# First query weights loaded and folded ahead of the key projection, fewer dummy matmuls, and the input split on three engines

### What is the reference?

```python
# per core: x is 256 x 256; 16 heads, nope 128, rope 64, latent (LORA) 64
q = (x @ Wq.T)                                    # per head 192 = 128 nope + 64 rope
ckv = x @ Wkva.T                                  # 64 latent + 64 rope key
c = rms_norm(ckv[:, :64]) * norm_weight
k_nope, v = split(c @ Wkvb.T)                     # per head 128 + 128
q_pe, k_pe = rope(q_pe), rope(ckv[:, 64:])        # one position's cos and sin for all tokens
attn = softmax(causal((q_full @ k_full.T) * SCALE))
x = layernorm(x + (attn @ v) @ Wo.T)
x = layernorm(x + down(silu(x @ w_gate.T) * (x @ w_up.T)))
```

### Which lines change?

The load of the first pair's weights is put first in the queue, then the input, then the key weights. On TensorE the first fold moves ahead of the key projection, with two dummies between them; queries of pair 0 follow the projection directly, then two dummies, folds 1 and 2 and the key's transposes; queries 0 and fold 2 leave their old places. The dummies behind the projection, nine and five, fall to two and two. The split of the input into parts is cut in two: column block 0 on ScalarE and VectorE, block 1 on GpSimd, with a semaphore for each. The other engines' queues are reordered to match, and the copies of pair 0's transposes stand earlier.

```diff
--- before.py
+++ after.py
@@ -140,8 +140,8 @@
             sem(n) for n in ("row_products", "row_ready", "spread_done", "spread_ready", "k_swapped"))
         ckv_done, ckv_ready, ssq_ready, msq_ready, rms_ready, c_ready = (
             sem(n) for n in ("ckv_done", "ckv_ready", "ssq_ready", "msq_ready", "rms_ready", "c_ready"))
-        kt_done, kt_hi_ready, kt_lo_ready, xt_hi_ready, xt_lo_ready = (
-            sem(n) for n in ("kt_done", "kt_hi_ready", "kt_lo_ready", "xt_hi_ready", "xt_lo_ready"))
+        kt_done, kt_hi_ready, kt_lo_ready = sem("kt_done"), sem("kt_hi_ready"), sem("kt_lo_ready")
+        xt_hi_ready, xt_lo_ready = ([sem(f"{n}{c}") for c in range(NC)] for n in ("xt_hi_ready", "xt_lo_ready"))
         a_done, a_hi_ready, a_lo_ready, pe_hi_ready, pe_lo_ready = (
             sem(n) for n in ("a_done", "a_hi_ready", "a_lo_ready", "pe_hi_ready", "pe_lo_ready"))
         b_done, b_hi_ready, b_lo_ready = sem("b_done"), sem("b_hi_ready"), sem("b_lo_ready")
@@ -230,9 +230,10 @@
                     sp.wait_ge(late_lo_ready, 1)
                 sp.dma_start(ff_raw[:, i % F_SLOTS, :], wff[i]).then_inc(ff_loaded[i], 16)
 
+            load_a(0)
+            sp.dma_start(xt[:, :, :], xt_in).then_inc(xt_loaded, 16)
             sp.dma_start(wkvat[:, :, :], wkva).then_inc(wkva_loaded, 16)
-            sp.dma_start(xt[:, :, :], xt_in).then_inc(xt_loaded, 16)
-            for s in range(A_SLOTS):
+            for s in range(1, A_SLOTS):
                 load_a(s)
             load_b(0)
             load_b(1)
@@ -283,7 +284,6 @@
                 last.then_inc(a_done, 1)
 
             def queries(s):
-                pe.wait_ge(xt_lo_ready, 1)
                 if s >= 2:
                     pe.wait_ge(q_lo_ready, 1 if s == 2 else s)
                 pe.wait_ge(a_lo_ready, s + 1)
@@ -291,6 +291,8 @@
                 for h in range(2):
                     n = 2 * s + h
                     for c in range(NC):
+                        if n == 0:
+                            pe.wait_ge(xt_lo_ready[c], 1)
                         last = three(q_bank(s)[:, h, :], a_hi[:, c, n, :], a_lo[:, c, n, :], xt_hi[:, c, :], xt_lo[:, c, :],
                                      c == 0, c == NC - 1)
                 last.then_inc(q_done, 1)
@@ -386,25 +388,25 @@
             nc.tensor.matmul(spread_ps[:, 0:ROW], ones[:, :], row[:, :], start=True, stop=True)\
                 .then_inc(spread_done, 1)
             keep_busy(5, t_ps[0])
+            fold_a(0)
+            keep_busy(2, t_ps[0])
+            pe.wait_ge(xt_loaded, 16)
             pe.wait_ge(wkva_loaded, 16)
-            pe.wait_ge(xt_loaded, 16)
             for t in range(NT):
                 for c in range(NC):
                     last = nc.tensor.matmul(ckv_ps[:, t * P:(t + 1) * P], xt[:, c, t * P:(t + 1) * P], wkvat[:, c, :],
                                             start=(c == 0), stop=(c == NC - 1))
             last.then_inc(ckv_done, 1)
-            keep_busy(9, t_ps[0])
-            fold_a(0)
-            keep_busy(5, t_ps[0])
+            queries(0)
+            keep_busy(2, t_ps[0])
             fold_a(1)
+            fold_a(2)
             pe.wait_ge(c_ready, 1)
             pe.wait_ge(ident_ready, 1)
             for t in range(NT):
                 last = nc.tensor.transpose(kt_ps[:, t * P:(t + 1) * P], ckv[:, t, :], ident[:, :])
             last.then_inc(kt_done, 1)
-            queries(0)
             queries(1)
-            fold_a(2)
             pe.wait_ge(kt_lo_ready, 1)
             scores(0)
             queries(2)
@@ -540,7 +542,8 @@
 
             act.dma_start(line[:, :], line_in).then_inc(line_loaded, 16)
             act.wait_ge(xt_loaded, 16)
-            copy(xt_hi[:, :, :], xt[:, :, :]).then_inc(xt_hi_ready, 1)
+            copy(xt_hi[:, 0, :], xt[:, 0, :]).then_inc(xt_hi_ready[0], 1)
+            fold_hi(0)
             act.wait_ge(ckv_done, 1)
             for t in range(NT):
                 last = nc.scalar.activation(squares[:, t, :], ckv_ps[:, t * P:t * P + LORA], ACT.Square,
@@ -548,25 +551,25 @@
             last.then_inc(ssq_ready, 1)
             copy(k_raw[:, :, :], ckv_ps[:, 0:NT * P].rearrange("p (t d) -> p t d", t=NT)[:, :, LORA:P])\
                 .then_inc(ckv_ready, 1)
-            fold_hi(0)
+            q_parts(0)
             fold_hi(1)
+            fold_hi(2)
             act.wait_ge(kt_done, 1)
             copy(kt[:, :], kt_ps[:, 0:P])
             copy(kt_hi[:, :], kt_ps[:, 0:S]).then_inc(kt_hi_ready, 1)
-            q_parts(0)
             q_parts(1)
-            fold_hi(2)
             for h in range(2):
                 exps(0, h)
             q_parts(2)
             fold_hi(3)
-            for h in range(2):
-                exps(1, h)
+            exps(1, 0)
             b_high(0)
+            pt_copy(0)
+            exps(1, 1)
 
             for s in range(NP):
-                pt_copy(s)
                 if s >= 1:
+                    pt_copy(s)
                     o_high(s - 1)
                 for j in SPLIT_IN[s]:
                     gate_up_high(j)
@@ -686,10 +689,11 @@
                 last = tt(row[0:1, ROW_SWAP + k * HALF:ROW_SWAP + (k + 1) * HALF], cs_prod[:, HALF:], cs_prod[:, 0:HALF],
                           ALU.subtract)
             last.then_inc(row_ready, 1)
-            dve.wait_ge(xt_hi_ready, 1)
-            low(xt_lo[:, :, :], xt[:, :, :], xt_hi[:, :, :]).then_inc(xt_lo_ready, 1)
             dve.wait_ge(spread_done, 1)
             nc.vector.tensor_copy(spread[:, :], spread_ps[:, 0:ROW]).then_inc(spread_ready, 1)
+            dve.wait_ge(xt_hi_ready[0], 1)
+            low(xt_lo[:, 0, :], xt[:, 0, :], xt_hi[:, 0, :]).then_inc(xt_lo_ready[0], 1)
+            fold_lo(0)
             dve.wait_ge(ssq_ready, 1)
             nc.vector.tensor_scalar(msq[:, :], ssq[:, :], 1.0 / LORA, RMS_EPS, ALU.mult, ALU.add).then_inc(msq_ready, 1)
 
@@ -707,32 +711,34 @@
                 last = stt(ckv[:, t, 0:LORA], ckv_ps[:, t * P:t * P + LORA], rms[:, t:t + 1], spread[:, 0:LORA], ALU.mult,
                            ALU.mult)
             last.then_inc(c_ready, 1)
-            fold_lo(0)
+            q_low(0)
             fold_lo(1)
+            fold_lo(2)
             dve.wait_ge(kt_hi_ready, 1)
             low(kt_lo[:, :], kt_ps[:, 0:S], kt_hi[:, :]).then_inc(kt_lo_ready, 1)
-            q_low(0)
+            maxima(0, 0)
             q_low(1)
-            fold_lo(2)
-            for h in range(2):
-                maxima(0, h)
+            maxima(0, 1)
             for h in range(2):
                 row_reciprocals(0, h)
             q_low(2)
             fold_lo(3)
             for h in range(2):
                 maxima(1, h)
-            for h in range(2):
-                row_reciprocals(1, h)
+            row_reciprocals(1, 0)
+            pt_copy(0)
             b_low(0)
 
             for s in range(NP):
-                pt_copy(s)
+                if s >= 1:
+                    pt_copy(s)
                 if s >= NP - 3:
                     o_low(s - 1)
                 if s + 2 < NP:
-                    for h in range(2):
-                        maxima(s + 2, h)
+                    maxima(s + 2, 0)
+                    if s == 0:
+                        row_reciprocals(1, 1)
+                    maxima(s + 2, 1)
                 if 1 <= s < NP - 3:
                     o_low(s - 1)
                 for j in SPLIT_IN[s]:
@@ -849,10 +855,14 @@
             pool.wait_ge(zeroed, 2)
             nc.gpsimd.affine_select(out=mask[:, P:2 * P], in_=mask[:, P:2 * P], compare_op=ALU.is_ge, fill=MASKED,
                                     base=0, pattern=[[-1, P]], channel_multiplier=1).then_inc(mask_ready, 1)
+            rope_parts(0)
+            pool.wait_ge(xt_loaded, 16)
+            keep(xt_hi[:, 1, :], xt[:, 1, :]).then_inc(xt_hi_ready[1], 1)
+            pool.wait_ge(xt_hi_ready[1], 1)
+            low(xt_lo[:, 1, :], xt[:, 1, :], xt_hi[:, 1, :]).then_inc(xt_lo_ready[1], 1)
             pool.wait_ge(msq_ready, 1)
             pool.wait_ge(mhalf_ready, 1)
             nc.gpsimd.tensor_tensor(rms[:, :], msq[:, :], mhalf[:, :], ALU.pow).then_inc(rms_ready, 1)
-            rope_parts(0)
             rope_parts(1)
             rope_parts(2)
             rope_parts(3)
```

### What does the profiler show before the change?

How to read it: one execution, slowest core, us unless ns; L and a number is a source line. 1 busy time by engine, 2 the same in 40 slices (tenths; PEclk the granted TensorE clock), 3 DMA queues, 4 the chain that set the end, 5 groups by cost and what they waited for, 6 DMA issues and landing times.

```text
span 84.6 us, 1795 instructions; the slowest of 8 cores (83.3 to 84.6 us)
## 1 busy us (share of the span) xinstructions
PE 78.8 (93%) x618; PEld 71.8 (85%) x618; DVE 49.9 (59%) x181; ACT 41.8 (49%) x140; POOL 39.2 (46%) x76
## 2 busy tenths in 40 slices
PE   4999999999999999999999999999999999999800
PEld 4999999997987979989798876879988899999700
DVE  3442642837647967669678797423542657984450
ACT  4223145595689777968969868310113045531000
POOL 5000994070969183390701508972089999000220
PEclk9999999999999999999999999999999999999995
DMA  1969999999878725029150600042000000000011
GB/s 24 232 210 324 278 283 345 259 238 297 288 266 110 243 72 155 0 63 296 52 147 8 225 23 0 0 159 97 0 0 0 0 0 0 8 0 4 0 62 62
DMA packets 3755, 10.21 MB, mean 121 GB/s; under 512 B 417, under 2 KB 802, under 8 KB 3746
## 3 DMA queue, kind: packets, MB, share of 16 engines
q1 hardware_dynamic: 3744, 10.09, 41.0%
q10 hardware_dynamic: 2, 0.00, 0.0%
HBM read 9.83 MB, written 0.26 MB: 119 GB/s over the span
## 4 chain that ended last, share of the span: by engine, by line
PE 76%; ACT 9%; DVE 7%; issue 3%; POOLq 1%; POOL 1%
PE t_ps L270 7%; ACT prob L519 7%; PE t_ps L315 6%; PE a_ps L279 5%; PE o_ps L330 5%; PE b_ps L340 4%; PE q_ps L263 4%; PE q_ps L265 4%; PE q_ps L264 4%; PE s_ps L304 3%; PE s_ps L263 3%; PE s_ps L264 3%; PE s_ps L265 3%; DVE prob L632 2%; PE t_ps L393 2%
## 5 line engine op out<-in xcount | busy, mean ns | idle before, releaser
L820 POOL TENSOR_SCALAR prob<-prob,rrow 128x128 f32<-128x128 f32 (+1 forms) x32 | 13.1, 425 | 21.2 <-DVE rrow L639 21.1
L519 ACT ACTIVATE prob<-prob,nmax 128x128 f32<-128x128 f32 (+1 forms) x32 | 14.2, 444 | 5.4 <-DVE nmax L632 5.4
L632 DVE CUSTOM_DVE_ANT_0 prob<-s_ps,mask 128x128 f32<-128x128 f32 (+1 forms) x32 | 9.6, 353 | 0.2
L808 POOL TENSOR_TENSOR ff_lo<-ff_raw,ff_hi 128x512 fp32r<-128x512 f32 x7 | 9.0, 1286 | 0.6
L839 POOL TENSOR_TENSOR rstd<-vareps,mhalf 128x1 f32<-128x1 f32 x4 | 2.2, 550 | 12.9 <-DVE vareps L663 12.9
L263 PE MATMUL q_ps<-xt_hi,a_hi 128*128 128x256 f32 x28 | 8.0, 287 | 0.0
L265 PE MATMUL q_ps<-xt_hi,a_lo 128*128 128x256 f32 x28 | 7.9, 282 | 0.0
L264 PE MATMUL q_ps<-xt_lo,a_hi 128*128 128x256 f32 x28 | 7.9, 282 | 0.0
L270 PE MATMUL t_ps<-warm 128*128 128x256 f32 x31 | 6.6, 374 | 1.2 <-DVE warm L672 1.2
L279 PE MATMUL a_ps<-wa_raw 128*128 128x64 f32 x56 | 7.0, 268 | 0.0
L315 PE MATMUL t_ps<-ident,prob 128*128 128x128 f32 x48 | 7.0, 282 | 0.0
(11 more groups left out here) (182 smaller groups left out, 231.3 us busy)
## 6 DMA issues: line engine op xcount, KB each, us to landing
wa_raw<-wa_dram SPq DMA_DIRECT2D x8, 448.0 KB, 6.7
ff_raw<-wff_dram SPq DMA_DIRECT2D x6, 512.0 KB, 5.4
wb_raw<-wb_dram SPq DMA_DIRECT2D x8, 320.0 KB, 4.8
xt<-xt_dram SPq DMA_DIRECT2D x1, 256.0 KB, 3.1
out_dram<-y SPq DMA_DIRECT2D x2, 128.0 KB, 2.0
wkvat<-wkva_dram SPq DMA_DIRECT2D x1, 128.0 KB, 2.3
line<-line_dram ACTq DMA_DIRECT2D x1, 0.8 KB
```

The lines of the kernel that those rows point to most:

```text
L519: last = nc.scalar.activation(prob[:, i, h, cols], prob[:, i, h, cols], ACT.Exp, bias=nmax[:, i, h, t:t + 1], scale=-1.0, accum_out=rowsum ...
L632: last = nc.vector.tensor_tensor_reduce(out=prob[:, i, h, cols], in0=s_ps[h][:, cols], in1=mask[:, (1 - t) * P:2 * P], scale=-SCALE, scala ...
L808: return nc.gpsimd.tensor_tensor(to, of, high.bitcast(F32), ALU.subtract)
L820: last = nc.gpsimd.tensor_scalar(prob[:, i, h, cols], prob[:, i, h, cols], rrow[:, i, h, t:t + 1], 1.0, ALU.mult, ALU.mult)
```

### What were the times without the change?

| what | before |
|---|---|
| time, median of 3 | 86.52 us |
| time of the profiled execution | 86.44 us |
| span of its cores | 83.3 to 84.6 us |
| TensorE busy | 78.8 us (93% of the span) |
| VectorE, ScalarE, GpSimd busy | 49.9, 41.8, 39.2 us |
| share of the chain that ended last on TensorE | 76% |
| dummy matmuls (L270) | 31, of which 6.6 us busy |
| HBM read | 9.83 MB |

### What happened to the run time?

Faster: a run takes 1.2% less time than it did.

The kernel after takes 85.09 us (median of five runs, 84.95 to 86.63) against 86.52 us before. The ratio is 0.9879, 95% interval 0.9846 to 0.9913: 1.05 us of 86.5 us less, with an interval of 0.75 to 1.33 us.

What follows compares the result with a forecast made beforehand. TensorE was taken to set the end, through when it reaches the first scores. 1.2 us of dummies less 0.2 of waits, fold and projection about cancelling, gave about 1.0 us less: 85.5 us, range 84.8 to 86.5 us.

Steps and rivals of the forecast that it cites:

- What counts is when TensorE comes to the first scores.: Behind the third fold, first scores at 14.76 us before; TensorE claimed full from 20 to 26 us, later stages bound by it.
- reordered, not added: Everything besides dummies, fold and projection: no added work; first pair's queries fill the norm chain's time on three engines.
- Ten dummies, all at the fast price: 1.2 us.: Dummy matmuls cut from 14 to 4, each at the fast 0.12 us, to save 1.2 us.
- The fold moves to the slow side and the projection to the fast; these about cancel.: First fold, 0.84 us fast, takes up to 1.6 us at 5.81 us; projection could take 0.9 us instead of 1.6.
- At most some tenths of waiting at the projection: TensorE reaches the projection at about 7.5 us, key weights closing the same 832 KB; waits put at 0.2 us.
- The strongest way to the other side: Fold's short matmuls or a weights wait at 5.8 us delay the speed-up; projection and first queries at half pace, 87.4 us.

### Why was the prediction right, and by which sizes?

Main cause, and the measured outcome. The change brought 1.05 us (ratio 0.9879, where 1.0 us was forecast), and it is no single saving. With ten of the dummy matmuls behind the key projection cut, and nothing else changed, the kernel took 85.79 us against 86.13 (ratio 0.996). With only a later part of the queues of ScalarE and VectorE changed (on ScalarE one exponential of pair 1 put behind two copies; this is the late order below) it took 85.77 us (0.996). With both it took 85.46 us (0.992). The last third, 0.35 us, is what is left to the rest of the change: the first pair's weights, fold and queries moved forward, the input split on three engines and the queues reordered to match. It is a difference of two ratios, each uncertain by 0.002 to 0.003, so by itself it is hardly clear of noise, and no run has that part alone.

"What counts is when TensorE comes to the first scores." Half right. Those came 0.70 us earlier in the profiled executions (median core, 14.46 to 13.76 us). But the prediction took TensorE to be full behind them because its busy time was 6.00 of 6.00 us in the window from 20 to 26 us. It was not: from the transposes of pair 1 to the next fold it took 3.65 us before on every core and 3.30 us after. A wait of TensorE for pair 3's queries was hidden in modelled ends of matmuls, and the chain of waits before did show it, as a path through ScalarE and VectorE from 15 to 26.5 us. The prediction called the new order of their queues "reordered, not added"; it is worth a third of the gain. That order is the cause, and not an earlier start of these engines: undone in the kernel after, with everything else kept, the stretch was 3.70 us or more on all eight cores, and made alone in the kernel before, it was 3.30 us on all eight. In the chains of all eight kernels that were profiled ScalarE has 8 or 9% where the late order is the old one (three kernels) and no listed share where it is the new one (five). The two engines' queues were changed together; which of them matters was not tried.

"Ten dummies, all at the fast price: 1.2 us." The price is right. Put back behind the first queries in the kernel after, they lengthened projection to first scores from 6.10 to 7.25 us, 1.15 us. But cut alone they brought 0.35 us in the time, since TensorE then stood up to 0.89 us before the folds, waiting for weights that land behind the key's. Those dummies covered a wait as well.

"The fold moves to the slow side and the projection to the fast; these about cancel." The trace bears out the second half: the projection takes 1.13 us busy on all eight cores, where it took 1.05 to 1.80 us before (on two cores it was fast already). When TensorE speeds up differs by core, in both kernels. On some the fold ran fast too (1.00 or 1.01 us on cores 0, 1, 3, 6 and 7), on core 5 it took 1.70 us. On those five cores neither piece paid the slow price, which is a little better than the even exchange that was forecast. The slow and fast prices, 0.24 and 0.12 us for one dummy, I take for the engine at 1.2 and 2.4 GHz: with the loads in the old order, matmuls of the same width started every 0.21 us where the record grants 0.50, and every 0.12 us where it grants 1.00. At the start of every kernel here the column of the granted clock prints 1.00 at either price, so there only the durations show it. The Trainium skill, "TensorE: Matmul & The Clock Gate", section "What's actually happening", says that "the default state is throttled, and activity releases the throttle"; the trace agrees, with 0.24 us at the start and 0.12 us later.

"At most some tenths of waiting at the projection" was the mis-sized term: 0.2 us was put in, and the wait for the key weights was 0 to 1.32 us on the eight cores, median 0.88. The argument was that the 832 KB that have to land first do so by 6.9 us in either order. It took the soonest landing seen for the usual one; the projection began between 7.05 and 8.93 us. Part of the wait was made up by the exchange of fold and projection; at the first scores 0.70 us of the 1.2 were left, so the sum was 1.2 less 0.5 instead of less 0.2.

That the forecast of 1.0 us less met the measured 1.05 us is in part luck, because errors offset each other. It had 0.3 us too much up to the first scores, and it left out two gains behind them: 0.35 us from the late order and 0.21 us between first scores and the transposes of pair 1. What the traces show adds up to 1.26 us (0.70, 0.35 and 0.21), inside the interval of 0.75 to 1.33 us for the whole. The first scores of a single execution are the loosest of the three: with nothing changed ahead of them they came at 14.46 us in one execution and at 14.17 us in another.

The 0.21 us: the stretch from first scores to the transposes of pair 1 is 10.98 to 11.00 us in every kernel with the start as before and 10.76 to 10.78 us in every one with the new start, whichever late order, dummies or loads they had. Of the difference 0.14 us lies between the first scores and the queries right behind them (1.30 or 1.31 us before, 1.16 us after, on every core). In the kernel before, the third fold stands directly ahead of the first scores, and those queries need its low part. Whether that is the cause was not tried.

The strongest way to the other side was a wait ahead of the fold that puts off the fast clock, at 87.4 us. It did not happen in the measured kernel, where the fold began at 5.06 to 5.61 us without a wait. It is what the new order of the loads guards against: with the loads in the old order the fold waited up to 2.29 us, the granted clock fell to 0.50 on five of eight cores in the execution of 87.51 us, and the median was 88.97 us against 86.14 (ratio 1.032). How much of the latter is the fallen clock is not shown.

### What carries over to other kernels?

Move a step forward on the busiest engine only together with its load: here the same reordering is worth 1.2% less time with the fold's weights first in the queue and costs 3.2% more with them third. Dummy matmuls have two prices, the matmuls and the wait they cover, so try their removal alone before counting it as gain. And where the busiest engine prints 100% busy, compare the distances between the starts of repeated stages: here one of them was a third of a microsecond longer than the next (3.65 against 3.30 us), which was a hidden wait, and it was cured in the queues of two other engines.

### What did the runs show of the hardware?

- The granted clock fell after waits of 1.4 to 2.3 us. With the loads in the old order, idle times of 1.36 to 2.29 us ahead of the fold were followed on five cores by a granted clock of 0.50 (1.2 GHz) from 9 to 11 us. Idle times of 0.93 to 1.35 us on the three other cores of the same execution were not, and neither were the waits of 0.20 to 1.32 us ahead of the projection in the kernel after. The length of the wait need not be what decides: on the five cores TensorE had sped up before it (the five dummies ahead took 1.14 to 1.39 us) and on the three it had not (1.52 us). Having sped up is not enough by itself, though: with the dummies cut and the late order changed in the kernel before, one core had sped up (0.91 us for the five), waited 1.31 us ahead of the fold and kept 1.00. The Trainium skill, "TensorE: Matmul & The Clock Gate", section "HAM oscillation — how this bites in real kernels", tells of the same fall between bursts of matmuls that wait for transfers; here one wait at the start was enough. First scores came at 15.62 to 16.58 us on the five cores against 14.10 to 14.52 us on the others, 1.1 us or more, the longer waits included.
- One load landed at very different times on cores that run the same program. In the kernel after the 128 KB of key weights, third in the queue, let the projection start at 7.05 us on one core and 8.93 us on another; on the latter they landed 7.16 us after their issue, though the 256 KB issued just before them took 3.5 us.
- The point at which TensorE speeds up differed between cores of one execution by about 2 us (an estimate from durations), with the same instructions. In the kernel after, the five dummies that start at 4.29 us took 0.93 us on core 1, mostly at the fast price, while on core 5 they took 1.52 us and the fold behind them, from 5.61 us, took 1.70 us, almost all of it at the slow price.
